# A low-rank conditioner and an attention block on eight cores: the second weight laid out in DRAM as one contiguous block for each load

**Trace summary.** How to read it: one execution, slowest core, us unless ns; L and a number is a source line. 1 busy time by engine, 2 the same in 40 slices (tenths; PEclk the granted TensorE clock), 3 DMA queues, 4 the chain that set the end, 5 groups by cost and what they waited for, 6 DMA issues and landing times.

```text
span 130.1 us, 1860 instructions; the slowest of 8 cores (124.9 to 130.1 us)
## 1 busy us (share of the span) xinstructions
PE 104.6 (80%) x687; PEld 76.4 (59%) x687; DVE 57.2 (44%) x136; ACT 58.0 (45%) x124; POOL 11.9 (9%) x26
## 2 busy tenths in 40 slices
PE   0018978259439899799999948999999999999990
PEld 0018524015114486588779827888888888888870
DVE  1116002000001286997838599267674418533352
ACT  4402010013340246788675878499997222222300
POOL 6000000000000339000004200500000000000000
PEclk9999999986955999999999997799999999999999
DMA  1999999999999994000000000000000004000004
GB/s 16 118 285 309 373 271 326 173 337 302 258 347 330 335 349 174 10 3 5 3 0 0 0 5 0 0 0 0 0 0 5 0 0 161 0 0 3 0 0 161
DMA packets 4280, 15.15 MB, mean 116 GB/s; under 512 B 628, under 2 KB 680, under 8 KB 3888
## 3 DMA queue, kind: packets, MB, share of 16 engines
q1 hardware_dynamic: 4272, 15.04, 38.0%
HBM read 13.99 MB, written 1.05 MB: 116 GB/s over the span
## 4 chain that ended last, share of the span: by engine, by line
PE 62%; DMA 20%; SPq 8%; DVE 5%; issue 2%; ACT 1%
DMA stream<-cond_w 20%; SPq L350 6%; PE ps_q L813 6%; PE ps_q L812 6%; PE ps_q L811 6%; PE ps_q L979 6%; PE ps_c L963 6%; PE ps_c L813 5%; PE ps_c L812 5%; PE ps_c L811 5%; PE ps_c L1004 3%; PE ps_q L847 3%; PE ps_q L886 2%; PE ps_c L956 2%; PE ps_c L989 2%; DVE stream L666 2%
## 5 line engine op out<-in xcount | busy, mean ns | idle before, releaser
L512 ACT ACTIVATE x_sb<-ps_q,vec_cols 128x512 f32<-128x512 f32 x16 | 11.1, 694 | 17.0 <-PE ps_q L813 17.0
L886 PE MATMUL ps_q<-stream,hid 128*32 128x256 f32 x128 | 12.0, 500 | 7.3 <-DMA stream<-cond_w 7.3
L811 PE MATMUL ps_q<-h_hi,w_hi 128*128 128x512 f32 x32 | 13.1, 409 | 0.0
L813 PE MATMUL ps_q<-h_lo,w_hi 128*128 128x512 f32 x32 | 12.7, 398 | 0.0
L722 DVE TENSOR_TENSOR gelu_lo<-x_sb,gelu_hi 128x512 fp32r<-128x512 f32 x16 | 11.0, 690 | 3.9 <-ACT x_sb L512 3.1
L812 PE MATMUL ps_q<-h_hi,w_lo 128*128 128x512 f32 x32 | 12.7, 397 | 0.0
L812 PE MATMUL ps_c<-gelu_hi,w_lo 128*128 128x512 f32 x32 | 12.5, 389 | 0.0
L813 PE MATMUL ps_c<-gelu_lo,w_hi 128*128 128x512 f32 x32 | 12.5, 389 | 0.0
L811 PE MATMUL ps_c<-gelu_hi,w_hi 128*128 128x512 f32 x32 | 12.4, 389 | 0.0
L886 PEld LDWEIGHTS ps_q<-stream,hid 128*32 128x32 f32 x128 | 3.9, 133 | 13.3 <-DMA stream<-cond_w 9.7
L401 POOL TENSOR_TENSOR stream<-stream,film_sb 128x512 f32<-128x512 f32 x8 | 8.7, 1104 | 30.9 <-DVE stream L712 27.6
(11 more groups left out here) (125 smaller groups left out, 176.4 us busy)
## 6 DMA issues: line engine op xcount, KB each, us to landing
stream<-cond_w SPq DMA_DIRECT2D x16, 512.0 KB, 18.4
stream<-mlp_w SPq DMA_DIRECT2D x2, 1024.0 KB, 21.2
x_sb<-x_t SPq DMA_DIRECT2D x1, 1024.0 KB, 12.5
film_raw<-film SPq DMA_DIRECT2D x2, 512.0 KB, 22.0
out_t<-gz SPq DMA_DIRECT2D x4, 256.0 KB, 2.0
qk_sb<-qk_t SPq DMA_DIRECT2D x1, 512.0 KB, 21.4
vp_in_sb<-v_t_proj SPq DMA_DIRECT2D x1, 512.0 KB, 21.0
w1c_sb<-cond_w SPq DMA_DIRECT2D x1, 256.0 KB, 7.4
```

Of the source, the lines that this page charges most:

```text
L512: act.activation(gelu_f[:, n % UR, :], u_slot[n % UR][:, :], ACT.Gelu, bias=cols["mlp_b1"][:, j:j + 1]).then_inc(gelu_done, 1)
L811: pe.matmul(outp, w_hi, r_hi, start=start, stop=False)
L813: return pe.matmul(outp, w_hi, r_lo, start=False, stop=stop)
L886: last = pe.matmul(factor_ps[m][32 * g:32 * g + 32, :], hid[:, k, odd, :], w2c_sb(m)[:, k, odd, g, :], start=False, stop=ends)
```

**Timings so far.**

| | before |
|---|---|
| time, median of 3 runs | 131.54 us (130.75 to 131.64) |
| time of the profiled execution | 131.92 us |
| its span, slowest core (core 2) | 130.1 us |
| spans of the cores 0 to 7 | 125.4, 130.1, 130.1, 124.9, 124.9, 129.1, 129.1, 126.2 us |
| busy: PE, PEld, DVE, ACT, POOL | 104.6, 76.4, 57.2, 58.0, 11.9 us |
| HBM read by one core | 13.99 MB |
| chain that ended last, shares | PE 62%, DMA 20%, issue of DMA 8%, DVE 5% |

**Task.**

```python
def _L0_cond_ref(x, ada_emb, ln_g, ln_b, W1, b1, W2, b2):     # x [128, 64, 256], rank 8
    h = gelu(_layernorm(ada_emb, ln_g, ln_b) @ W1 + b1)
    w = h @ W2 + b2
    a1, bb1, a2, bb2 = jnp.split(w, 4, axis=-1)               # each to [B, D, RANK]
    y = einsum('btd,bdr->btr', x, a1)
    y = gelu(einsum('btr,bdr->btd', y, bb1))
    y = einsum('btd,bdr->btr', y, a2)
    return einsum('btr,bdr->btd', y, bb2) + x

def _L1_cond_ref(x, cond, ...):                               # on its result
    h = film(rmsnorm(x, norm1_w), cond, film1_w, film1_b)
    x = x + softmax(Q @ K.T * D ** -0.5) @ V @ proj_w + proj_b    # Q, K, V from h, 64 tokens
    h = film(rmsnorm(x, norm2_w), cond, film2_w, film2_b)
    return x + gelu(h @ mlp_w1 + mlp_b1) @ mlp_w2 + mlp_b2
```

**Modification.** The array `cond_w2` is arranged on the host with the even and odd ranks outside of the partitions. Each load then reads 128 rows of 4 KB that follow one another, where it read rows of 4 KB at a pitch of 8 KB. The tile in SBUF, the loads' order and their sizes stay.

```diff
-    w2c_d = dram("cond_w2", [4, KT, P, 2, R // 2, D])
+    w2c_d = dram("cond_w2", [4, KT, 2, P, R // 2, D])
...
-                        sp.dma_start(w2c_sb(m)[:, k, odd], w2c_d[m, k, :, odd]).then_inc(w2c_in[m][k][odd], 16)
+                        sp.dma_start(w2c_sb(m)[:, k, odd], w2c_d[m, k, odd]).then_inc(w2c_in[m][k][odd], 16)
...
-        "cond_w2": np.ascontiguousarray(np.asarray(L0_cond_W2).reshape(KT, P, 4, D, R // 2, 2).transpose(2, 0, 1, 5, 4, 3)),
+        "cond_w2": np.ascontiguousarray(np.asarray(L0_cond_W2).reshape(KT, P, 4, D, R // 2, 2).transpose(2, 0, 5, 1, 4, 3)),
```

**Outcome.** Faster: a run takes 3.1% less time than it did.

The changed kernel takes 127.19 us (126.67 to 127.51) where the kernel before took 131.31 us in the same comparison: a ratio of 0.9687, with a 95% interval of 0.9637 to 0.9737.

The account below looks back on a forecast made before the run. The prediction took the second weight's sixteen loads to bound the kernel up to 38 us, TensorE behind. By the neighbours' summed rates, 131.54 - 0.25 = 131.3 us; it forecast 131.2 us, between 128.4 and 132.6.

Parts of the forecast that it names:

- The loads set the pace, and all behind is TensorE's: Up to 38 us the second weight's sixteen loads set the pace; about 92 us behind is mostly TensorE, blind to DRAM layout.
- The pitch costs under 1%, read from two neighbouring cores: Cores 2 and 3 together move 634 GB/s on pitched rows, 639 on contiguous loads; closing the pitch gives back about 0.25 us.
- The DMA share: Busy share of the DMA engines, 0.96 to 1.03 in the rows read, taken to show engines taken up in either layout.
- the uneven split between neighbours: Cores 2 and 3, pitched 297 and 337 GB/s, contiguous 335 and 304: only who gets more differs, the sum by under 1%.
- Microsecond for microsecond: The change is worth what it does to the rate of the second weight's sixteen loads; time gained there shortens the kernel equally.
- The alternative that came: Layout causes core 2's higher later rate: loads at 335 instead of about 299 GB/s save 3.4 us, 128.2 us; chance three in ten.
- The alternative in which closely packed rows are slower: Packed rows of sixteen engines press on the same memory: rate 299 to about 285 GB/s, loads end 1.5 us later, 133.0 us.

**Why the prediction was wrong.**

**The loads set the pace, and all behind is TensorE's.** The prediction took the sixteen loads of the second weight for what sets the pace up to 38 us, and the 92 us behind for work that does not see where a weight lay. Right. On the slowest core the last factor product, the last that uses this weight, starts at 35.8 us in place of 42.7 us, and the end follows.

**The pitch costs under 1%, read from two neighbouring cores.** This step failed, and with it the forecast of no change. The prediction compared one stretch of pitched rows (6.5 to 13.0 us, 634 GB/s on cores 2 and 3 together) with one of contiguous loads (39.0 to 45.5 us, 639 GB/s) and made 0.25 us of the difference (131.3 us by its sum, 131.2 us as its forecast). That stretch was a good one. In the same trace the loads ran at 216 to 252 GB/s on every core between 19.5 and 26 us, and at 67 to 74 on one core of each pair in the first 6.5 us. The contiguous blocks brought those to 323 to 332 and to 134 to 164, while between 6.5 and 13 us nothing was won. On core 3 the good stretch was not of pitched rows alone either. This is an estimate: by 13 us core 3 had moved 3.0 MB, and only 2.4 MB stand ahead of the contiguous input `x` in the queue. The DMA share, 0.97 to 1.03 in the rows that the prediction read (it says 0.96), was close to 1 from 6.5 us on in good stretches and in bad ones: it tells that the engines had packets under way, not that the bytes moved as fast as they could.

The step also took the uneven split between neighbours for none of the layout's doing. From 6.5 to 32.5 us core 2 moved 297 GB/s in the mean before and 333 after, core 3 329 before and 324 after: the gain was nearly all on the core that had been held back.

**Main cause.** The change took the rows of each load from a pitch of 8 KB, an even number of 4 KB steps, to one of 4 KB, and the low rates of 216 to 252 GB/s between 19.5 and 26 us went to 323 to 332. At a pitch of an even number of steps all rows of one load lie on even steps, or all on odd ones, counted from the start of the array. Rows farther apart but at an odd number of steps, 12 KB, took 0.9715 of the time before, nearly as good as blocks at 0.9687, so contiguity is not needed for most of the gain. At 16 KB and at 24 KB the kernel took as long as before (1.0037 and 0.9987). With the pitch of 8 KB kept and only the loads put in the order even, even, odd, odd in place of even, odd, even, odd, it took 1.0549 of the time before; the same order on blocks took 0.9658. So the loss depends on whether the rows of a load, and of its neighbours in the queue, lie on even or odd steps, and the alternation in the kernel before already hid a part of it. That loads on like steps press on the same part of the memory is the reading that fits; no run shows the memory itself.

The Trainium skill, in "DMA: Bandwidth & Descriptors" under "Latency and other measured facts", tells of copies with 16 KiB rows that lose rate at row pitches that are large powers of two, 2 MiB and more, and get it back with 4 KiB of padding, and infers, unverified, that streams alias on memory channels. The cure is the same here (12 KB in place of 8 KB gave 0.9715 of the time), but with rows of 4 KB the loss is there at 8 KB already, and at 24 KB, which is no power of two; the measurements decide.

**Who loses.** Before, one core of each pair 0/1, 2/3, 4/5, 6/7 was starved at the start (67 to 74 GB/s against 114 to 136) and in the end 3 to 5 us longer than the other, and the slowest core is the metric. From 6.5 to 32.5 us the four cores held back moved 297 to 305 GB/s in the mean and the other four 319 to 329; with blocks all eight moved 324 to 333. An even split alone does not pay: with only the first four loads as blocks all cores moved 294 to 304 GB/s, and the time stayed at 0.9972. The Trainium skill, in "HBM Reference" under "Specifications (TRN2)", has two cores share one domain of about 716 GB/s. The trace agrees to within 1%: in stretches of 6.5 us up to 45.5 us the largest sum of a pair was 721 GB/s before (cores 4 and 5, 13.0 to 19.5 us) and 698 after.

**Where in the stream.** With only the first four of the sixteen loads contiguous the kernel took 0.9972 of the time before, with only the last twelve 0.9744. The faster start that the first blocks give (114 to 151 GB/s on every core in the first 6.5 us) is lost again to the low rate behind 19.5 us (207 to 233 GB/s); the gain comes from the twelve loads after the first factor.

**Microsecond for microsecond.** The prediction held that what the loads gain the kernel gains. On the mean of the eight cores this was right: the last factor product starts 4.8 us earlier and the span is 4.7 us shorter. On the slowest cores, which make the metric, the start is 6.9 us earlier and the span 4.8 us shorter, since on the slowest core after the change the 52 products behind took 9.16 us at a mean granted clock of 0.64, where they took 6.07 us at 1.00 on the slowest core before.

**The alternative that came.** The prediction gave three chances in ten to a case in which core 2's loads went at its later 335 GB/s in place of about 299, worth 3.4 us, 128.2 us; its range began above that, at 128.4 us. This case came, and its rates were right (333 in place of 297). The kernel took 127.19 us. What the case left out is the start, where core 2 moved 67 GB/s before and 149 after: in 6.5 us that is 0.53 MB, by estimate 1.6 us at 333 GB/s. With it the two make 5.0 us, and the span became 4.8 us shorter. The alternative in which closely packed rows are slower (133.0 us) did not come.

**What stays open.** Why the low rate comes on all cores just between 19.5 and 26 us, why one core of a pair is held back and not both, and which parts of the memory the 4 KB steps choose. No run shows which rows were in flight together, only in which order their loads stood in the queue; the order even, even, odd, odd also puts neighbouring loads 1 MB apart in DRAM in place of 4 KB, and no run separates the two. At 24 KB the time was that of before, but the loss was spread over other stretches, and at 12 KB a part of it stayed (271 to 295 GB/s between 6.5 and 13 us, 299 to 333 with blocks), so even and odd steps are not the whole map. Why the clock fell behind the loads on the two longest cores of the changed kernel was not looked into.

**What to carry to other kernels.**

Where the end hangs on a stream of loads, read its rate stretch by stretch on all cores before calling a layout harmless; one stretch in which the rate is good says nothing of the others. Rows of 4 KB whose pitch in DRAM is an even multiple of 4 KB are suspect when all cores load at once (8, 16 and 24 KB were slow here): lay each load out as one block, or try a pitch of an odd number of 4 KB steps (12 KB, the only one tried, took 0.9715 of the time). If the layout is given, let a load on even steps and one on odd steps take turns in the queue; the order even, even, odd, odd cost 5.5% here.

**What was not expected of the hardware.**

- The pitch of 12 KB was nearly as fast as contiguous blocks (0.9715, with an interval of 0.9605 to 0.9825, against 0.9687), while 16 and 24 KB were as slow as 8 KB.
- The order of sixteen loads of equal size, with their addresses unchanged, was worth 5.5% of the kernel at the pitch of 8 KB, and nothing on contiguous blocks (0.9658 against 0.9687 of the time before).
- Under the pitched rows the two cores of a pair were not slowed alike: 67 and 125 GB/s on cores 2 and 3 in the first 6.5 us, 149 and 140 with blocks.
